# Expert weights loaded in pieces of two chunks, each requested nine chunks ahead of TensorE

## The diff under test

LOADS becomes [1, 1] and 22 loads of two chunks. A load from chunk 10 on (lo > LOAD_LEAD = 9) is issued only when SP has seen gate_up reach lo - 9 in the first mixture; moe_phase returns a function, reached, that makes this wait. The semaphores of the loads are a ring of eight, each used for every eighth load with rising counts. What SP issues behind the experts stands behind these waits.

```diff
-LOADS = [1, 1, 2] + [6] * 7
+LOADS = [1, 1] + [2] * 22
+LOAD_LEAD = 9
+LOAD_RING = 8
...
                     if q == lo:
-                        act.wait_ge(pr.loaded[g], 16)
+                        act.wait_ge(pr.loaded[g % LOAD_RING], 16 * (g // LOAD_RING + 1))
...
                         if q == lo:
-                            pool.wait_ge(pr.loaded[g], 16)
+                            pool.wait_ge(pr.loaded[g % LOAD_RING], 16 * (g // LOAD_RING + 1))
...
-        return norm, engines, added
+
+        def reached(engine, q):
+
+            engine.wait_ge(gate_up.sem, gate_up.at(q))
+
+        return norm, engines, added, reached
...
-        def load_experts(sp, groups):
+        def load_experts(sp, groups, reached=None):
             for g in groups:
                 lo, hi = GROUPS[g]
-                sp.dma_start(pr.raw[:, lo:hi, :], experts[:, lo:hi, :]).then_inc(pr.loaded[g], 16)
+                if lo > LOAD_LEAD:
+                    reached(sp, lo - LOAD_LEAD)
+                sp.dma_start(pr.raw[:, lo:hi, :], experts[:, lo:hi, :]).then_inc(pr.loaded[g % LOAD_RING], 16)
...
-                load_rest(sp)
+                load_rest(sp, reached)
```

More of the change, by code:

```diff
@@ L2479, in macaron_kernel @@
         pr.mamba_in = [ctx.enter_context(nc.semaphore(f"mamba_in_{layer}")) for layer in range(2)]
-        pr.loaded = [ctx.enter_context(nc.semaphore(f"experts_in_{g}")) for g in range(len(LOADS))]
+        pr.loaded = [ctx.enter_context(nc.semaphore(f"experts_in_{g}")) for g in range(LOAD_RING)]
         pr.ffn_high = [pr.sb("ffn_high0", [P, FFN_CUT], F32R)]
@@ L2488, in const, with load_rest @@
             return t[:, :], consts[0:t.shape[0], o[name][0]:o[name][1]]
-        def load_experts(sp, groups):
+        def load_experts(sp, groups, reached=None):
             for g in groups:
                 lo, hi = GROUPS[g]
-                sp.dma_start(pr.raw[:, lo:hi, :], experts[:, lo:hi, :]).then_inc(pr.loaded[g], 16)
+                if lo > LOAD_LEAD:
+                    reached(sp, lo - LOAD_LEAD)
+                sp.dma_start(pr.raw[:, lo:hi, :], experts[:, lo:hi, :]).then_inc(pr.loaded[g % LOAD_RING], 16)
         def load_first(sp):
             load_experts(sp, range(OPENING_LOADS, EARLY_LOADS))
-        def load_rest(sp):
-            load_experts(sp, range(EARLY_LOADS, len(GROUPS)))
+        def load_rest(sp, reached):
+            load_experts(sp, range(EARLY_LOADS, len(GROUPS)), reached)
             sp.dma_start(*const(pr.ffn_raw[:, 0:T], "mask")).then_inc(pr.mask_in, 16)
@@ L2545, in macaron_kernel @@
             pr.mamba_w = [pr.sb("mamba_w0", [P, MAMBA_PACK["total"]], ctx=mctx)]
-            norm_m, mixture_a, mixed = moe_phase(pr, "m0", X, None, spare, meanwhile=build_spread)
+            norm_m, mixture_a, mixed, reached = moe_phase(pr, "m0", X, None, spare, meanwhile=build_spread)
             pr.sel = pr.sb("sel", [64, 2 * DS, P], F32R, ctx=mctx)
@@ L2552, in macaron_kernel @@
         split = FirstLayer(pr, ffn)
-        norm_o, mixture_b, mixed_again = moe_phase(pr, "m2", X, scanned, spare, free=spread_done, first=split)
+        norm_o, mixture_b, mixed_again, _ = moe_phase(pr, "m2", X, scanned, spare, free=spread_done, first=split)
         ectx.close()
```

## What the kernel has to compute

```
x = L0_attn_x                                   # 8 x 512 x 128, one sequence per core
x = x + 0.5 * moe(layernorm(x))                 # 64 experts, top 8, and a shared expert
x = x + mamba(layernorm(x))                     # two layers, 256 channels, 16 states
x = x + 0.5 * moe(layernorm(x))                 # the same expert weights again
x = x + 0.5 * attention_block(layernorm(x))     # two layers
x = x + gated_cell(layernorm(x))
x = x + 0.5 * attention_block(layernorm(x))     # the same weights again
```

```
def _mlp(x, gw, uw, dw):
    return jax.nn.silu(x @ gw.T) * (x @ uw.T) @ dw.T
rw = _route(x, gate_w, gate_bias)               # T x 64, zero but for the 8 chosen experts
expert_out = jax.vmap(lambda gw_, uw_, dw_: _mlp(x, gw_, uw_, dw_))(Wg, Wu, Wd)
out = jnp.einsum('eth,te->th', expert_out, rw) + _mlp(x, Sg, Su, Sd)
```

## Baseline

| | us |
|---|---|
| median of 3 runs | 614.33 |
| lowest and highest | 613.16, 615.32 |
| the profiled execution, whole | 616.42 |
| its span on the slowest core (core 4) | 614.6 |
| spans of the other cores | 608.9 to 613.6 |
| TensorE busy | 579.7 (94%) |
| VectorE, ScalarE, GpSimd busy | 487.9, 424.2, 362.5 |
| DMA traffic | 29.81 MB, mean 48 GB/s |

### Its profile

One profiled execution on the slowest core, in us unless ns is written; L12 is line 12 of the kernel. 1 busy time (PEld: TensorE's weight loads), 2 busy tenths in 40 slices (PEclk: granted clock), 3 DMA queues, 4 the chain that ended last, 5 costly groups with the idle time before them and its releaser, 6 DMA issues.

```text
span 614.6 us, 9814 instructions; the slowest of 8 cores (608.9 to 614.6 us)
## 1 busy us (share of the span) xinstructions
PE 579.7 (94%) x3144; PEld 382.4 (62%) x3144; DVE 487.9 (79%) x874; ACT 424.2 (69%) x1033; POOL 362.5 (59%) x324
## 2 busy tenths in 40 slices
PE   8999999999999998999999998988998989899988
PEld 4888888743334433347778885765766746667666
DVE  5797766668997799959899886895898548967985
ACT  5776777477662875528688886785688566866875
POOL 3779899428983499835799994644072104501621
PEclk9888888888889999999999999988999999899999
DMA  8950000010000000004000000351041002401400
GB/s 224 335 188 2 0 2 0 2 47 1 0 1 0 0 1 1 0 21 123 2 1 1 1 2 0 129 168 67 21 132 50 1 0 86 113 1 38 136 28 18
DMA packets 11523, 29.81 MB, mean 48 GB/s; under 512 B 2384, under 2 KB 3152, under 8 KB 10064
## 3 DMA queue, kind: packets, MB, share of 16 engines
q1 hardware_dynamic: 11328, 29.12, 15.2%
q10 hardware_dynamic: 144, 0.07, 0.0%
HBM read 16.86 MB, written 0.26 MB: 28 GB/s over the span
## 4 chain that ended last, share of the span: by engine, by line
PE 72%; DVE 16%; issue 6%; ACT 4%; POOL 1%; DVEq 0%; POOLq 0%; ACTq 0%
PE banks L855 8%; PE banks L403 7%; PE banks L404 7%; PE banks L407 7%; PE banks L423 3%; PE banks L427 3%; PE banks L425 3%; PE banks L1868 3%; PE banks L1855 2%; PE banks L163 2%; DVE hs_mamba L1154 2%; PE banks L1836 2%; PE banks L1778 2%; DVE Pr L2254 2%; PE banks L798 2%
## 5 line engine op out<-in xcount | busy, mean ns | idle before, releaser
L609 POOL TENSOR_TENSOR hlm<-hm,hhm 128x512 fp32r<-128x512 f32 x88 | 122.6, 1398 | 7.6 <-ACT hhm L513 6.4
L284 DVE TENSOR_TENSOR gum<-banks,sgm 128x512 f32<-128x512 f32 x88 | 60.3, 688 | 32.5 <-ACT sgm L502 27.5
L2145 POOL TENSOR_TENSOR kf<-rot_a,rot_c 128x512 f32<-128x512 f32 x16 | 20.5, 1279 | 102.4 <-DMA rot_c<-rot_b 102.3
L502 ACT ACTIVATE sgm<-banks 128x512 f32<-128x512 f32 x92 | 54.3, 593 | 36.6 <-PE banks L407 36.4
L403 PE MATMUL banks<-xhm,wghm 128*128 128x512 f32 x184 | 76.2, 414 | 1.5 <-DVE hm L278 1.0
L407 PE MATMUL banks<-xlm,wghm 128*128 128x512 f32 x184 | 75.6, 411 | 0.4 <-DVE xlm L1582 0.4
L404 PE MATMUL banks<-xhm,wglm 128*128 128x512 f32 x184 | 75.3, 409 | 0.0
L1111 POOL TENSOR_TENSOR dBu_mamba<-dtu_mamba,Bs_mamba 128x1024 f32<-128x1024 f32 x30 | 70.2, 2354 | 6.5 <-ACT Bs_mamba L949 4.3
L1154 DVE TENSOR_TENSOR_SCAN hs_mamba<-banks,dBu_mamba 128x1024 f32<-128x1024 f32 x32 | 72.6, 2280 | 1.8 <-ACT banks L972 1.4
L855 PE MATMUL banks<-ffn_raw,ident 128*128 128x512 f32 x128 | 67.0, 651 | 0.8 <-DVE ffn_raw L1168 0.8
L513 ACT ACTIVATE hhm<-hm 128x512 fp32r<-128x512 f32 x88 | 55.0, 625 | 12.3 <-DVE hm L292 11.7
(11 more groups left out here) (250 smaller groups left out, 1370.8 us busy)
## 6 DMA issues: line engine op xcount, KB each, us to landing
rot_c<-rot_b SPq DMA_DIRECT2D x64, 128.0 KB, 2.0
expert_raw<-in_experts SPq DMA_DIRECT2D x7, 1152.0 KB, 17.8
V<-V SPq DMA_DIRECT2D x28, 128.0 KB, 2.4
ffn_raw<-in_ffn SPq DMA_DIRECT2D x2, 1109.0 KB, 7.8
rot<-in_consts SPq DMA_DIRECT2D x2, 1024.0 KB, 11.5
mamba_w<-in_mamba SPq DMA_DIRECT2D x2, 696.0 KB, 14.6
ffn_vec<-in_ffn SPq DMA_DIRECT2D x2, 453.5 KB, 26.0
expert_raw<-in_experts SPq DMA_DIRECT2D x2, 192.0 KB, 3.9
```

The lines of the kernel that those rows point to most:

```text
L284: dve.tensor_tensor(gu[:, q % EARLY, :], ps[:, 4 + q % 2, :], sg[:, q % 2, :], ALU.mult).then_inc(product.sem, 1)
L609: pool.tensor_tensor(hl[:, j % RING, :], h[:, j % HRING, :], hh[:, j % RING, :].bitcast(F32), ALU.subtract).then_inc(low.sem, 1)
```

## On the chip

Run time went down by 2.4%.

The changed kernel takes 598.76 us in the median (598.39 to 599.50, 4 runs), the kernel before 613.90 us beside it (613.16 to 615.32). The ratio is 0.9764 with a 95% interval of 0.9741 to 0.9788, or 15.1 us less; 599.1 was forecast.

The account below looks back on a forecast made before the run. TensorE, on 72% of the chain, was taken to bound the kernel, its clock at 0.81 from about 22 to 183 us. Savings 11.1 + 0.7 + 3.4 = 15.2 us: profiled 616.4 becomes 601.2, median 599.1; range 596.5 to 616.

Parts of the forecast that it names:

- Cost of the pieces, the waits and the queue behind them: First mixture's loads and SP's queue: counted as nothing; 4 us landing against 6.3 us available, some 20 us left before the mask.
- The traffic that remains: First mixture: 140 GB/s, share near 0.45 in 12 to 19 us; about 100 GB/s from 22 us, then 70 to 80.
- The sign "shares under 0.5 after 12 us": Among the signs of being right: DMA shares in the changed kernel's windows lie under 0.5 after 12 us.
- What the clock is worth: Full clock saves 11.1 us in first mixture, 0.7 in layer norm, 3.4 in first Mamba layer: 15.2 us.
- the case of no change: Rival: the clock falls at 21 us as before, from the start or a 0.45 share; 614.3 us, chance 0.27.
- the chance of 0.48 for the full clock: Likeliest case: granted clock stays up throughout, giving 599.1 us, own range 596.5 to 601.5; chance 0.48.
- Why the clock would stay up: First mixture: reduced traffic resembles the second mixture's opening, whose 0.28 share (97 GB/s) beside dense matmuls kept clock 1.00.
- "the traffic": Clock fall near 21 us in the first mixture: brought by memory traffic beside dense matmuls, so spreading loads prevents it.
- "the start": Rival cause of the 21 us fall: all engines going from idle to full; 614.3 us, within the same-clock chance 0.27.
- All rivals: Same clock 614.3 us (0.27), later fall 610 (0.13), low second mixture 616 to 618 (0.08), late pieces 602 or 617 (0.04).
- The rule of a peak-current limiter: Whole die: dense matmuls on a third core bring 13/16 clock while load lasts; pacing changes nothing, time stays 614 us.
- A reading: Profile slices before the change: granted clock at 8 tenths from the second to the thirteenth slice, 15 to 200 us.

Follow-up runs that it names:

- chip B: Chip of experiments 5 to 8; kernel before: 18 of 44 pairs low, median core span 610.25 us low, 595.25 us others.
- Experiments 4: Changed kernel, with SP reading all 46 chunks again into an unused scratch tile from the second mixture's fifth chunk on; 600.01 us.
- 8: Changed kernel, with chunks 0 to 23 loaded again in the second mixture as four 1152 KB loads at once; 599.36 to 601.63 us.
- experiment 5: Kernel before, with TensorE's first-mixture products waiting until the first Mamba weights have landed (about 38 us); 630.71, 631.68 and 633.77 us.
- 7: Changed kernel up to chunk 15, then six-chunk loads asked for all at once when seven chunks are done; 600.08, 600.87 and 601.38 us.
- chip C: Another chip, running the last group, many executions each: kernel before 599.9 us, changed kernel 598.6 us, ratio 0.9975.
- experiment 6: Changed kernel's two-chunk pieces, all asked for at once without waits; 597.85, 599.51, five from 612.10 to 613.70 us, one left out.
- run 281: Not a run's name: the words "run 281 to 284 matmuls" count matmuls per core in 65 us in the changed kernel's profile.

## Review

### Why the prediction was right, and where it was not

*Cost of the pieces, the waits and the queue behind them: nothing.* Right. From the page, DMA issues:

```profile
expert_raw<-in_experts SPq DMA_DIRECT2D x22, 384.0 KB, 3.2
```

A piece lands in 3.2 us (4 was taken, 6.3 us were there), and no wait in the first mixture is ended by an expert load after the opening. SP's timeline has the rest behind the last wait:

```profile
82.95 0.43 SPq L2510 DMA_DIRECT2D ffn_raw<-in_consts  x1
...
85.58 25.52 SPq L670 DMA_DIRECT2D mamba_w<-in_mamba  x2
```

The mask landed 4.3 us after its issue, at 87.3 us, and is cast at 107.6 us, so 20 us were left, as worked out.

*The traffic that remains* was met up to the place of the fall and put too low behind it. For 12 to 19 us the sum had 140 GB/s and a share near 0.45; core 1 has:

```profile
12.00:19.00 7.00, 6.66 (x30) 4.98 (x29) 6.83 (x53) 5.69 (x15) 4.33 (x7) 1.00 0.41 124
```

Behind that it had 100 GB/s and then 70 to 80; measured are 196 in 22 to 24 us, 100 up to 40 us and 92 from there. The 70 to 80 fit the chunk pace at 0.81: 39 chunks in 99.9 us, two of them for each 384 KB, give an estimate of 77 GB/s, and the same 39 in 88.8 us give 86. The sign "shares under 0.5 after 12 us" missed as well: 0.65 in 22 to 24 us, and 0.98 in 84 to 88 us, where what stands behind the last wait comes at once. The clock was 1.00 in both stretches.

*What the clock is worth:* 11.1, 0.7 and 3.4 us forecast, 11.1, 0.8 and 3.3 measured in the trace, 15.0 us between low and other cores on chip B, 15.1 us between the medians of the first result. Taking the worth from the second mixture and the second Mamba layer, not from the ratio 0.81, is what made it fit. The range of 596.5 to 616 held the case of no change too, so it tested little; 599.1 and the chance of 0.48 for the full clock are what the result bears out.

*Why the clock would stay up* is the step that went wrong in its reasons. The prediction read the second mixture's opening, 280 to 290 us with a share of 0.28, as a sign that such a share is harmless. Experiments 4 and 8 put a share near 0.9 there and the clock stayed (0 of 20 pairs on chip B), so the second mixture showed no sensitivity to traffic and could say nothing on what share is harmless. The forecast came true, but this evidence for it was worth nothing; so far it was luck. The prediction also set "the traffic" against "the start". On chip B it took the two together: traffic without matmuls (experiment 5), matmuls with the share at 0.42 from 12 to 22 us (the changed opening), and both together after 22 us (7) or in the second mixture (4, 8) left all pairs up; both together up to 22 us lowered 18 of 44 pairs with the large loads, 6 of 36 with the small ones, and 0 of 4 in the one execution with a lead of 27. By what path traffic takes part in it, no run shows.

*The fall as a property of the kernel.* All rivals took it that an execution falls or not by what the kernel does. On chip B the kernel before loses one to three pairs of four, by chance, in each execution; on chip C none in those that count. The chances of the cases were chances of the wrong thing: the 15 us are there in the first result and between low and other cores on chip B, and 1.5 us are there on chip C. The 599.1 forecast for the changed kernel holds in the first result and on chip C (598.6), and its nearest relatives on chip B took 599.4 to 601.6 us with a burst added. The 614 of the kernel before, from which the 599.1 was worked out, does not hold on chip C.

*The rule of a peak-current limiter* (the Trainium skill, "TensorE: Matmul & The Clock Gate", section "Seeing it yourself"). The level fits: 0.81 in the low stretches of the earlier trace rows and of experiment 6. That dense matmuls on a whole die suffice, the runs contradict: in the profile of the changed kernel all eight cores run 281 to 284 matmuls in 65 us at 1.00. That the die is the unit does not hold for the falls counted here: in experiment 6 cores 2 and 3 are low while 0 and 1 of the same die are not. In the executions left out all four cores of a die do lose clock together.

*A reading.* The prediction has the granted clock at 8 tenths up to the thirteenth slice (200 us). In the earlier trace rows these slices end with the twelfth, at 184 us, as the windows say; no term of the sum rests on it.

*Open.* How many chunks ahead are safe: a lead of 27 has one execution on chip B. Whether small loads without waits fall less often than large ones (6 of 36 pairs against 18 of 44) is not settled, so neither is what the smaller pieces add to the pacing. Why a low stretch lasts to 182 us, long after the traffic, wasn't tried.

### What to carry to other kernels

Loads that are needed over a long stretch can be asked for at the pace of their use, with a lead of a few landing times: it cost nothing here, where the lead covers the landing, and it takes full traffic away from the opening, where on one of the two chips compared it lowered TensorE's clock for far longer than the traffic lasted. Price such a fall by a stretch of the same kernel that ran at the other level, not by the ratio of the clocks. And before a difference in clock is taken for a property of a kernel, look at every core of several executions, on more than one chip: the slowest of eight cores made of two low pairs in five a loss of 15 us in 11 executions of 11.

### What the runs showed of the hardware that was not expected

Neighbouring cores lose the clock in pairs (0 and 1, 2 and 3, and so on), with or without the other pair of their die: in one execution cores 2 and 3 had a mean of 0.948 and 0.943, cores 0 and 1 had 1.000 and 0.997. The low stretch keeps its place in the two profiles that show one: from 21 to 23 us until about 182 us, at 0.81, in the kernel before and in the one without waits. Chips differ: with the same program one has 18 of 44 pairs low and another 0 of 112. And a DMA share of 0.88 or more beside dense matmuls, for 12 to 30 us, left the clock at 1.00 in three later places of the program (experiments 4, 7 and 8).
